# Spreading the combine weights by a contraction over 128 rows instead of 18

## The diff under test

The matrix and the transposed combine weights become 128 rows high. The lower 110 rows of the matrix are zero and come from the host with it; the copy out of PSUM takes all 128 rows, of which the lower 110 hold whatever the bank held before, and the zeros drop them. The matmul's own line is unchanged: its operands now have 128 rows.

```diff
-        spread_raw = sb(raws, "spread_raw", [2 * G, FT * P])
+        spread_raw = sb(raws, "spread_raw", [P, FT * P])
...
-        spread = sb(late, "spread", [2 * G, FT * P], F32R)
+        spread = sb(late, "spread", [P, FT * P], F32R)
...
-        combT = sb(late, "combT", [2 * G, B * S], F32R)
+        combT = sb(late, "combT", [P, B * S], F32R)
...
-        combT0 = sb(late, "combT0", [2 * G, NT], F32R)
+        combT0 = sb(late, "combT0", [P, NT], F32R)
...
                 for k, i in enumerate(comb_banks[w]):
-                    m = copy(combT[:, (w + k) * NT:(w + k + 1) * NT] if w else combT0[:], bank[i][0:2 * G, 0:NT])
+                    m = copy(combT[:, (w + k) * NT:(w + k + 1) * NT] if w else combT0[:], bank[i][:, 0:NT])
...
-    arrays["spread"] = spread.reshape(2 * (experts + 1), -1)
+    arrays["spread"] = np.zeros((P, spread.shape[2]), np.float32)
+    arrays["spread"][:2 * (experts + 1)] = spread.reshape(2 * (experts + 1), -1)
```

## The computation

```python
probs = softmax(xf @ gate_w.T)
weights, indices = top_k(probs, 2)
weights = weights / weights.sum(-1, keepdims=True)
combine = einsum('tk,tke->te', weights, one_hot(indices, E))
g = einsum('td,edh->teh', xf, w_gate)
u = einsum('td,edh->teh', xf, w_up)
h = silu(g) * u
out = einsum('teh,ehd,te->td', h, w_down, combine)
sgate = sigmoid(xf @ shgate_w)[:, None]
out = out + sgate * ((silu(xf @ shw_gate) * (xf @ shw_up)) @ shw_down)
```

## Where the time went without the edit

| what | value |
|---|---|
| profiled execution: its own time | 832.36 us |
| its span, first to last instruction | 830.5 us |
| TensorE matmul busy | 798.9 us (96%), 5396 matmuls |
| VectorE busy | 574.9 us (69%) |
| ScalarE busy | 434.7 us (52%) |
| granted TensorE clock, mean | 0.997 |
| chain that ended last, share of TensorE | 86% |
| the spreading matmul (L666) | x56, 492 ns median |
| the ScalarE copy of `spread` | x1, 1680 ns |
| load of `spread` | 126 KB; the queue moved up to 386 GB/s between 500 and 545 us |

### Profiler output for the unedited kernel

The page is one execution under the profiler, slowest core; times in us unless marked ns, Lnnn a source line. Parts: engine busy times, 40 slices in busy tenths (PEclk is TensorE's granted clock), DMA queues, the critical chain, the costliest instruction groups (busy, mean ns, idle before and its releaser), DMA issues.

```text
span 830.5 us, 16404 instructions
## 1 busy us (share of the span) xinstructions
PE 798.9 (96%) x5396; PEld 714.3 (86%) x5396; DVE 574.9 (69%) x1245; ACT 434.7 (52%) x1246; POOL 326.7 (39%) x436
## 2 busy tenths in 40 slices
PE   5989999999999999999999999899999999999996
PEld 4878999999999999999999999666777777777774
DVE  4999688688688688688688877589474445445443
ACT  3767666666666666666666666646532222222221
POOL 3666555555555555555555544565500000000000
PEclk9999999999999999999999999999999999999998
DMA  8530000000000000000000004400000000000000
GB/s 253 160 111 15 2 2 26 0 0 25 0 0 25 0 0 25 0 0 25 0 0 13 1 2 144 137 2 0 1 1 26 0 1 25 0 0 0 25 0 25
DMA packets 29264, 22.32 MB, mean 27 GB/s; under 512 B 1706, under 2 KB 28699, under 8 KB 29229
## 3 DMA queue, kind: packets, MB, share of 16 engines
q1 hardware_dynamic: 29229, 21.88, 8.7%
HBM read 19.78 MB, written 2.10 MB: 26 GB/s over the span
## 4 chain that ended last, share of the span: by engine, by line
PE 86%; DVE 10%; issue 2%; ACT 1%; DMA 0%; POOL 0%; SPq 0%; DVEq 0%; ACTq 0%
PE bank L472 78%; PE bank L666 3%; PE bank L559 2%; PE bank L560 2%; DVE psum_half L1073 1%; DVE psum L1081 1%; DVE smax L1063 1%; DVE qk_lo L1057 1%; PE bank L490 1%; DVE wo_lo L953 1%; PE bank L721 1%; DMA x<-in_L_wmod 0%; DVE vals L1089 0%; PE bank L504 0%; DVE fu L1295 0%
## 5 line engine op out<-in xcount | busy, mean ns | idle before, releaser
L472 PE MATMUL bank<-h_hi,wq_hi 128*128 (+1 forms) x768 | 219.8, 286 | 4.5 <-DVE h_lo L953 4.5
L472 PE MATMUL bank<-h_hi,wq_lo 128*128 (+1 forms) x768 | 218.1, 284 | 0.0
L472 PE MATMUL bank<-h_lo,wq_hi 128*128 (+1 forms) x768 | 218.1, 284 | 0.0
L472 PEld LDWEIGHTS bank<-h_hi,wq_hi 128*128 128x128 f32 x768 | 148.3, 193 | 5.0 <-POOL wq_lo L1361 4.8
L1375 POOL TENSOR_TENSOR psum_lo<-psum,psum_hi 128x256 fp32r<-128x256 f32 x128 | 94.9, 741 | 137.1 <-ACT psum_hi L776 137.1
L472 PEld LDWEIGHTS bank<-h_hi,wq_lo 128*128 128x128 f32 x768 | 148.3, 193 | 0.0
L472 PEld LDWEIGHTS bank<-h_lo,wq_hi 128*128 128x128 f32 x768 | 148.2, 193 | 0.0
L776 ACT ACTIVATE qsum<-bank 128x256 f32<-128x256 f32 x128 | 48.9, 382 | 142.8 <-PE bank L560 142.8
L795 ACT ACTIVATE probs<-bank,smax 128x256 f32<-128x256 f32 x256 | 118.1, 470 | 0.0
L1081 DVE SCALAR_TENSOR_TENSOR psum<-probs,rinv,psum_half 128x256 f32<-128x256 f32 x128 | 104.5, 816 | 14.2 <-POOL psum_half L1369 13.2
L1063 DVE TENSOR_REDUCE smax<-bank 128x2 f32<-128x512 f32 x128 | 88.0, 688 | 27.7 <-PE bank L472 26.1
(11 more groups left out here) (191 smaller groups left out, 1833.6 us busy)
## 6 DMA issues: line engine op xcount, KB each, us to landing
wraw<-in_L_attn_w_qkv SPq DMA_DIRECT2D x48, 128.0 KB, 2.6
x_ln<-in_L_attn_x SPq DMA_DIRECT2D x8, 256.0 KB, 3.1
wraw<-in_L_attn_w_o SPq DMA_DIRECT2D x16, 128.0 KB, 2.8
x_res<-in_L_attn_x SPq DMA_DIRECT2D x8, 256.0 KB, 2.7
out<-xn SPq DMA_DIRECT2D x4, 512.0 KB, 2.8
graw<-in_L_ffn_w_gate SPq DMA_DIRECT2D x2, 704.0 KB, 5.5
uraw<-in_L_ffn_w_up SPq DMA_DIRECT2D x2, 704.0 KB, 5.2
draw<-in_L_ffn_w_down SPq DMA_DIRECT2D x1, 1408.0 KB, 6.1
```

The source lines that it names most:

```text
L472: mm = nc.tensor.matmul(dst, lhs[k][i], rhs[k][j], start=start and k == 0 and m == 0, stop=stop and k == n - 1 and m == 2, skip_group_chec ...
```

## On the chip

Faster: a run takes 2.2% less time than it did.

The changed kernel took 813.58 us (median of 4 runs, 813.55 to 814.01) against 832.31 us for the kernel before in the same comparison: a ratio of 0.9778, 95% interval 0.9761 to 0.9795. That is 18.7 us less. The profiled span went from 830.5 to 811.8 us.

What follows compares the result with a forecast made beforehand. TensorE was taken to set the time in the experts' loop; 16.0 us from 42 loop steps and 3.8 us from the first tile, together 19.8 us saved, gave 813 us, range 810 to 817.5.

Steps and rivals of the forecast that it cites:

- The pause belongs to the jump in rows, so it should vanish: Around each spreading matmul: 0.38 us beyond its own slot, put down to the jump between 128 and 18 rows; gone with 128.
- The loop gives back 42 times 0.38 us, 16.0 us: Experts' loop: each of 42 steps loses the 0.38 us pause at its spreading matmul, 16.0 us in all.
- The first tile gives back ten of its 14 pauses, 3.8 us: First tile: TensorE sometimes waits for VectorE's low part instead, so only ten of 14 steps count, 3.8 us.
- What was added is small: ScalarE copies as long per row as before; load grows from 126 to 896 KB, about 2 us, before TensorE needs it.
- VectorE and ScalarE keep up with the shorter step: Experts' loop: both engines have slack for a step of 4.4 instead of 4.8 us.
- The sum: Whole kernel: 16.0 us from the loop and 3.8 us from the first tile, together 19.8 us less.
- The strongest way to the other side: Pause not due to row count stays; sevenfold load delays the first tile by 2 us, for 835 us; slower given 0.03.

## Looking back

### Why the prediction was right

The main cause: in the experts' part each spreading matmul (18 rows; it multiplies `spread` by the combine weights) stood among matmuls of 128 or 96 rows, and neither its weights nor those of the matmul behind it were loaded ahead of time. Both loads started with their own matmul, after 0.37 and 0.24 us in which the loader stood idle. With the spreading matmul alone put back to 18 rows, and all the rest of the change kept, the kernel took 832.32 us against 832.17 us for the kernel before and 813.58 us for the changed one.

The experts' part is a first tile of 14 steps, written out, and a loop of 42 steps. A step has one spreading matmul, behind the last u matmul and, in the loop, ahead of the down projection.

- **The pause belongs to the jump in rows, so it should vanish.** That held. Before, the last u matmul and the second down matmul of a loop step started 1.08 us apart; after, 0.69 us. Issued twice in a row, the 18-row matmul added 0.23 us to a step, which is its own slot: the extra cost lies in entering and leaving, not in the matmul. With 64 rows the kernel took 831.89 us and with 65 rows 813.17 us, so 18 and 64 rows pay for the jump, 65 and 128 do not. The Trainium skill, "TensorEngine Tiling (Array Packing)", lists 64-row and 32-row tilings beside the full 128 rows (Tiling Modes) and says "Mode switching requires drain" (Key Properties). The edge between 64 and 65 rows agrees with that; what TensorE does inside the 0.38 us no trace here shows.
- **The loop gives back 42 times 0.38 us, 16.0 us.** That held within 0.2 us. From the loop's first spreading matmul to its last the time fell from 199.44 to 183.57 us, 15.87 us over 41 distances. The first of them fell by only 0.20 us, as its down projection waited for VectorE; the other 40 fell by 0.39 us on average. The 42nd pause, behind the last spreading matmul, turned into waiting: the last down projection stood 1.42 us behind VectorE instead of 1.05.
- **The first tile gives back ten of its 14 pauses, 3.8 us.** This term was too large: it gave back 2.64 us (81.43 to 78.79 us). Where the down projection waits for the low part of the product, which VectorE makes, an earlier arrival only lengthens the wait. Three down projections of the tile waited so before and seven after; the waits that the profile names went from three with 2.2 us in all to four with 3.1 us. Only six of the 14 steps lost their pause whole.
- **What was added is small.** It cost nothing that shows. The ScalarE copy of the matrix took 1683 ns for 128 rows and 1680 for 18; the larger load landed 7 us before that copy began; and the run with 18 rows, which has the larger load and the taller copies, was no slower than the kernel before.
- **VectorE and ScalarE keep up with the shorter step.** That held but for the first loop step, where TensorE lost 0.2 us to the low part. In most loop steps the low part was ready 1.34 us ahead of the load that waits for it, where it had been 2.24 us.
- **The sum.** Forecast were 19.8 us; the loop and the first tile gave 18.5, and the medians differ by 18.7. Nearly all of the miss is the first tile. The parts before and behind, -0.80 and +0.52 us, are put down to the differences between runs: the runs with 18, 64 and 65 rows reached their first spreading matmul at 535.58, 536.96 and 536.24 us, and their last parts took 13.14, 13.13 and 12.40 us, in no order of rows.

The strongest way to the other side, a pause that belongs to something else and stays while the larger load delays the start, is refuted in both halves by the run with 18 rows.

### What to carry to other kernels

A weight load that starts with its own matmul, idle on "issue" and on no semaphore, is a place to look at: compare the rows of that matmul with those of its neighbours. The sign alone is not enough. In the changed kernel a load of 128 rows and one of 96 carry 0.35 and 0.37 us of "issue", and they start 0.12 and 0.11 us after VectorE has ended an operand of the matmuls behind them: look first for an operand that was finished just before.

In a stream of contractions over 128 rows, a short one of 18 or 64 rows cost 0.38 to 0.39 us more than a full one here; padding it with zero rows to 128 took that away, and 65 rows were enough. The weight load (182 and 187 ns) and the copy of the matrix (1680 and 1683 ns) took nearly as long for 18 rows as for 128, so the padding was free apart from SBUF and a larger load. Where such short matmuls can't be padded, put them side by side: two in a row paid for the pause once.

### What the runs showed that was not expected

- The edge is sharp: 64 rows cost as much as 18 (1.09 and 1.08 us over the same three distances), and 65 as little as 128 (0.70 and 0.69 us). 110 rows of zeros are more than it takes; 47 would do.
- Going in and coming out cost the same. With two 18-row matmuls in a row all four distances, from the last u matmul to the second down matmul, are 0.33 us instead of 0.23: each jump delays the matmul at it by 0.10 us, and the one behind that by another 0.10. With a single 18-row matmul the second and the third of these delays fall on the same matmul: the three distances are 0.32, 0.42 and 0.34 us.
- The changed kernel still has places that look the same. Its transposes over 10 rows in the first tile start 0.32 us behind a 128-row matmul (595.91 and 596.23 us), and behind them the second 128-row matmul starts 0.33 us after the first (597.07 and 597.40 us). No run changed these, so the cause there is not shown.
